# Load stage of a gated two-block kernel: row copies and slot norms to ScalarE, all context squares to GpSimd, last rows loaded unit by unit on SyncE

## The chip, the cores and the metric

The kernel runs on one core of one Trainium2 chip. The metric is the device time of one execution in microseconds (us), the median of several runs. One execution of the kernel before was also recorded by the hardware profiler; all rows shown here come from that one. Engines are named as in the profile: PE is TensorE's matmul side, PEld its weight load, DVE is VectorE, ACT is ScalarE, POOL is GpSimd, SP is SyncE, which only issues transfers.

## The reference, cut to what matters

Eight batches: `x` is 8 x 56 x 128, the context is 8 x 1500 x 128. The first of four blocks aligns each batch's 1500 context rows with its 56 normalised tokens by dynamic time warping. Its distances are what the load stage prepares:

```python
def _pairwise_euclidean(a, b):
    aa = jnp.sum(a * a, axis=-1)[:, None]
    bb = jnp.sum(b * b, axis=-1)[None, :]
    ab = a @ b.T
    return jnp.sqrt(jnp.maximum(aa + bb - 2.0 * ab, 0.0))
...
x = x + jnp.tanh(g_xattn[0]) * _L0_xattn_ref(ctx_1024, _layernorm(x, axis=-1))
x = x + jnp.tanh(g_ffn[0]) * _L0_ffn_ref(_layernorm(x, axis=-1), ...)
x = x + jnp.tanh(g_xattn[1]) * _L1_xattn_ref(_layernorm(x, axis=-1), ctx_1024, ...)
```

`a` is the context (`aa` its squared row norms), `b` the normalised tokens (`bb`). The recurrence over the cost matrix, its backtracking, a soft mixture of experts (whose 512 slot rows are first divided by their own norm, `rms_norm`), a linear cross block and a top-2 mixture follow.

## The kernel before, in words

The program is written by hand, one instruction stream for each engine, with semaphores between them; every engine runs its stream in the order of the code. Only the load stage is touched by the change. It is cut into 12 units: unit `u` is a third `t` of the 1500 context rows for a pair `q` of batches. A third is 5 chunks (TC) of 100 rows (N), so a unit is 2 batches x 5 chunks x 100 rows of 128 numbers, 512,000 bytes. `ctx_n` holds the context with the 100 rows of a chunk on partitions.

- **Loads.** SP issues, for each unit, two transfers of rows 0 to 95 of each chunk (MAIN = 96; line L361), after the two of `x` (L355); the slots `se_n` are loaded after unit 2 (L365). Rows 96 to 99 of all chunks come by eight transfers of their own, one a batch, on ACT's queue (L469), at the very start of ACT's stream; all of them count on one semaphore, `ctx_rest`.
- **PE**, per loop turn `u`: 10 transposes of the unit (L649, into three PSUM banks), the products of unit u-1 with the tokens (L663), and the turning of unit u-2's products back to rows on partitions (L674). In turn 0 it also transposes the four token tiles (L636).
- **ACT**, per turn: copies the two transposed halves of the unit out of PSUM, summing them on the way (L486, two copies), and squares the fifth chunk of each half with a running sum (L496, two squares).
- **POOL**: squares the other four chunks of both halves (POOL_SQ = 4, L439) into a ring of two buffers. Square `u` waits until the sum of unit u-2 is taken.
- **DVE**, per turn: copies the products of unit u-1 out of PSUM and adds `bb` (`rows_out`, L1043), adds `aa` to the turned products of unit u-2 and stores them on the diagonals of `prod` (`store_products`, L1067, two instructions), and sums POOL's squares of unit u (`add_squares`, L1050). In turn 5 it also takes the slots' norms (`slot_sums`, L1078, L1081) and in turn 8 scales the slots (`slots_normalised`, L1085 to L1088).

Before the loop DVE normalises the tokens (L985 to L1003) and sums their squares (L1034). After the last store the wave begins: PE transposes diagonals, ACT takes the root, and DVE runs the recurrence (first instruction L1127), one diagonal after the other.

## Time and profile before

| | us |
|---|---|
| median of 3 runs (lowest 326.25, highest 327.37) | 326.54 |
| the profiled execution's own time | 327.1 |
| its span, from first to last instruction | 325.3 |
| first transposes and first square of the load stage begin | 15.7 |
| last store of the load stage ends, the wave begins | 59.2 |
| DVE busy in the span | 213.9 |
| PE busy in the span | 223.4 |

Times within a row are counted from the start of the span. Busy time is averaged over stages with different limits, so it is the load stage's own rows that tell what bounds it.

### The profile page before, as it was taken

What the parts mean: (1) busy time and instruction counts of PE and PEld (TensorE: products, weight loads), DVE (VectorE), ACT (ScalarE), POOL (GpSimd) and SP (SyncE); (2) the same over time, 40 slices, a digit from 0 to 9 for tenths busy, and PEclk for the clock granted to TensorE, in tenths of its full rate; (3) what the DMA queues carried; (4) which work ended last, traced back from release to release, by engine and by line L of the source; (5) the groups of instructions that cost most, each with busy time, mean ns of one, the idle gap of its engine ahead of it and who ended that gap; (6) DMA issues with size and microseconds to landing.
All of it is one profiled execution on the core that took longest, in us unless ns stands there. A gap on an engine that the chain in (4) does not pass through costs nothing.

```text
span 325.3 us, 4340 instructions
## 1 busy us (share of the span) xinstructions
PE 223.4 (69%) x1315; PEld 141.3 (43%) x1315; DVE 213.9 (66%) x1039; ACT 143.2 (44%) x322; POOL 30.2 (9%) x35
## 2 busy tenths in 40 slices
PE   5099667455556443000008998999999899999996
PEld 5076333432223111000007993623333677777786
DVE  5459999899999996888888776921221452332122
ACT  4077552656655444000021755966455047434430
POOL 6076462000000000000000000000000000000000
PEclk9679997955555555555558999999999769999999
DMA  8999700600000004200000000000000000000000
GB/s 110 149 242 240 164 0 2 226 33 0 4 0 0 1 0 165 93 0 1 0 1 0 2 2 1 2 0 0 2 1 0 2 0 0 2 1 0 2 0 28
DMA packets 17916, 12.01 MB, mean 37 GB/s; under 512 B 1629, under 2 KB 15718, under 8 KB 17894
## 3 DMA queue, kind: packets, MB, share of 16 engines
q1 hardware_dynamic: 17382, 11.50, 15.6%
q10 hardware_dynamic: 512, 0.25, 0.5%
q8 instruction: 10, 0.16, 0.2%
q14 instruction: 12, 0.10, 0.1%
HBM read 11.52 MB, written 0.23 MB: 36 GB/s over the span
## 4 chain that ended last, share of the span: by engine, by line
PE 46%; DVE 40%; issue 5%; DMA 4%; ACT 3%; ACTq 1%; DVEq 0%
PE ps L929 9%; PE ps L916 8%; DVE region_w L1137 7%; DVE xsq_s L1159 6%; DVE xsq_s L1153 5%; PE ps L825 5%; PE ps L836 5%; DMA ctx_n<-in_ctx_dram 4%; PE ps L761 4%; DVE m_s L1130 3%; DVE xsq_s L1152 3%; DVE region_x L1114 3%; DVE region_d L1067 3%; DVE region_w L1127 3%; PE ps L649 2%
## 5 line engine op out<-in xcount | busy, mean ns | idle before, releaser
L750 PE MATMUL ps<-keys_x,ones 128*100 128x344 f32 x4 | 2.6, 802 | 44.5 <-ACT keys_x L549 44.5
L929 PEld LDWEIGHTS ps<-region_w,region_x 128*128 128x128 f32 x256 | 29.6, 192 | 2.2 <-issue 2.0
L618 ACT ACTIVATE region_x<-ps,b_t 128x448 f32<-128x448 f32 x32 | 20.0, 633 | 23.6 <-PE ps L916 21.2
L1137 DVE TENSOR_TENSOR_SCAN region_w<-m_s,region_w 128x100 f32<-128x100 f32 x70 | 29.7, 424 | 1.0 <-ACT region_w L519 0.6
L929 PE MATMUL ps<-region_w,region_x 128*128 128x128 f32 x256 | 29.7, 275 | 0.0
L713 PE MATMUL ps<-region_x,scaled_i 128*128 128x500 bf16 (+2 forms) x15 | 8.3, 553 | 30.3 <-ACT region_x L525 27.8
L595 ACT ACTIVATE region_d<-ps,d_inv 128x512 f32<-128x512 f32 x32 | 20.1, 684 | 16.5 <-PE ps L825 16.5
L916 PE MATMUL ps<-xt_s,region_x 128*128 128x448 f32 x64 | 25.7, 545 | 0.5 <-ACT xt_s L465 0.5
L439 POOL TENSOR_TENSOR region_x<-ctx_n 100x1024 f32<-100x1024 f32 x12 | 22.8, 1901 | 23.2 <-DVE aa_n L1050 13.8
L1159 DVE CUSTOM_DVE_ANT_0 xsq_s<-xsq_s,region_x 128x101 f32<-128x101 f32 x70 | 18.6, 266 | 6.1 <-ACT region_x L536 1.9
L1153 DVE SCALAR_TENSOR_TENSOR xsq_s<-key,keys 128x100 f32<-128x100 f32 x70 | 21.9, 313 | 0.0
L486 ACT ACTIVATE region_x<-ps 128x500 f32<-128x500 f32 x24 | 13.9, 583 | 18.3 <-PE ps L649 18.3
L525 ACT ACTIVATE region_x<-region_x,tiny 128x500 bf16<-128x500 bf16 (+2 forms) x15 | 10.2, 683 | 25.3 <-DVE region_x L1114 25.3
L750 PEld LDWEIGHTS ps<-keys_x,ones 128*100 128x100 f32 x4 | 1.0, 276 | 45.2 <-issue 45.2
L649 PE MATMUL ps<-ident,ctx_n 100*128 100x100 f32 x120 | 14.1, 271 | 9.4 <-DMA ctx_n<-in_ctx_dram 9.4
L549 ACT ACTIVATE keys_x<-keys,lane_sel 128x43 f32<-128x43 f32 x8 | 1.9, 317 | 42.1 <-DVE keys L1159 42.1
L1276 DVE SCALAR_TENSOR_TENSOR region_d<-ps,wt,region_d 128x128 f32<-128x128 f32 x24 | 6.7, 343 | 20.3 <-PE ps L929 20.2
L825 PE MATMUL ps<-region_x,region_d 56*128 56x512 f32 x64 | 18.9, 639 | 0.1
L836 PE MATMUL ps<-region_d 128*64 128x512 f32 x64 | 18.2, 617 | 0.1
L1114 DVE TENSOR_TENSOR region_x<-region_w 128x100 bf16<-128x100 f32 x70 | 18.2, 259 | 0.0
L1050 DVE TENSOR_REDUCE aa_n<-region_x 100x8 f32<-100x1024 f32 x12 | 14.4, 1200 | 5.6 <-POOL region_x L439 5.6
L1130 DVE TENSOR_TENSOR m_s<-region_w 128x100 f32<-128x100 f32 x70 | 17.9, 255 | 0.0
(183 smaller groups left out, 477.8 us busy)
## 6 DMA issues: line engine op xcount, KB each, us to landing
ctx_n<-in_ctx_dram SPq DMA_DIRECT2D x24, 240.0 KB, 6.4
region_x<-in_L_ffn_W_dram SPq DMA_DIRECT2D x1, 2048.0 KB, 9.0
w_s<-in_L_ffn_w_dram SPq DMA_DIRECT2D x2, 256.0 KB, 5.3
se_n<-n_L_ffn_slot_embeds_dram SPq DMA_DIRECT2D x1, 256.0 KB, 8.5
ctx_n<-in_ctx_dram ACTq DMA_DIRECT2D x8, 30.0 KB
x_s<-in_x_dram SPq DMA_DIRECT2D x2, 112.0 KB
out_dram<-x_s SPq DMA_DIRECT2D x4, 56.0 KB
wc_n<-in_L_xattn_W_dram SPq DMA_DIRECT2D x1, 128.0 KB
```

The costliest lines, as they stand in the source:

```text
L439: g.tensor_tensor(squares[0:N, u % 2, :, :, :], rows, rows, ALU.mult).then_inc(sq_up, 1)
L595: a.activation(h_s[:, n % NHR, :], bank(H_BANKS[n % 4]), ACT.Gelu, scale=d_inv[:, k, 2 * t + h:2 * t + h + 1]).then_inc(h_up, 1)
L649: last = T.transpose(bank(CT_BANKS[i % 3])[:, c * N:(c + 1) * N], ctx_v[0:N, 2 * q + h, TC * t + c, :], ident[0:N, 0:N])
L825: T.matmul(bank(H_BANKS[n % 4]), disp_t[SP * h:SP * h + S, t, k * P:(k + 1) * P], xw_s[SP * h:SP * h + S, t, :], start=True, stop=True).th ...
L836: last = T.matmul(ps[SP * h:SP * h + SP, t % 2, :], comb_t[:, k, at:at + SP], h_s[:, n % NHR, :], start=(k == 0), stop=(k == KS - 1))
L916: T.matmul(bank(n % 3)[:, 0:B * S], ew1_s[:, e, q * P:(q + 1) * P], tokens(xt_s[:, :]), start=True, stop=True).then_inc(eh_ps, 1)
L929: last = T.matmul(dst, ht_s[:, e % 2, q, t * P:(t + 1) * P], ew2_s[:, e, q, :], start=(q == 0), stop=(q == Q - 1))
L1114: v.tensor_tensor(side_r[:, ring(s), :], cost[:, s, 1:R], cost[:, s, 0:N], ALU.subtract).then_inc(gap_up, 1)
L1130: v.tensor_tensor(m_s[:, s % 3, :], cost[:, s, 1:R], cost[:, s, 0:N], ALU.min).then_inc(wave_m, 1)
L1137: v.tensor_tensor_scan(cost[:, s + 1, 1:R], m_s[:, s % 3, :], cost[:, s + 1, 1:R], cost[:, s + 1, 0:1], ALU.min, ALU.add).then_inc(wave_r, 1)
L1153: v.scalar_tensor_tensor(below[:, i % 2, 1:R], key4[:, :], keys[:, s + 1:s + 2], key4[:, :], ALU.is_lt, ALU.mult).then_inc(below_up, 1)
L1159: v.tensor_tensor_reduce(hit[:, i % 2, :], below[:, i % 2, :], move_w[:, s, :], 1.0, 0.0, ALU.add, ALU.max, keys[:, s:s + 1]).then_inc(key ...
```

## The change

The eight transfers on ACT's queue are gone: SP issues for each unit two transfers of rows 0 to 95 and two of rows 96 to 99, and PE and POOL wait for all four of their unit. POOL squares all five chunks, and DVE's sum takes all five. ACT no longer squares the fifth chunk; it copies the products out with `bb` as its bias (`rows_out`), takes the slots' squares, sums and root in its turn 5, and scales the slots in its turn 9. DVE keeps the sums, the diagonal stores and, in its turn 7, two small instructions on the 128 x 4 slot scales. The token sums count on a semaphore of their own, `bb_up`.

```diff
@@ sync
             for u in range(UN):
                 t, q = unit(u)
-                for b in (2 * q, 2 * q + 1):
-                    sp.dma_start(ctx_v[0:MAIN, b, TC * t:TC * t + TC, :],
-                                 ctx_in[b, TN * t:TN * t + TN, :].rearrange("(c p) d -> p c d", p=N)[0:MAIN, :, :])\
-                      .then_inc(ctx_part[u], 16)
+                for p0, p1 in ((0, MAIN), (MAIN, N)):
+                    for b in (2 * q, 2 * q + 1):
+                        sp.dma_start(ctx_v[p0:p1, b, TC * t:TC * t + TC, :],
+                                     ctx_in[b, TN * t:TN * t + TN, :].rearrange("(c p) d -> p c d", p=N)[p0:p1, :, :])\
+                          .then_inc(ctx_part[u], 16)
@@ gpsimd
-                if u == 0:
-                    pool.wait_ge(ctx_rest, 16 * B)
-                pool.wait_ge(ctx_part[u], 32)
+                pool.wait_ge(ctx_part[u], 64)
...
-                rows = ctx_v[0:N, 2 * q:2 * q + 2, TC * t:TC * t + POOL_SQ, :]
+                rows = ctx_v[0:N, 2 * q:2 * q + 2, TC * t:TC * t + TC, :]
                 g.tensor_tensor(squares[0:N, u % 2, :, :, :], rows, rows, ALU.mult).then_inc(sq_up, 1)
@@ scalar
-            for b in range(B):
-                act.dma_start(ctx_v[MAIN:N, b, :, :],
-                              ctx_in[b, :, :].rearrange("(c p) d -> p c d", p=N)[MAIN:N, :, :]).then_inc(ctx_rest, 16)
...
+            def rows_out(u):
 
                 t, q = unit(u)
...
+                act.wait_ge(prod_ps, u + 1)
+                if u == 0:
+                    act.wait_ge(bb_up, TT)
+                if u >= 2:
+                    act.wait_ge(turned_ps, 2 * (u - 1))
+                a.activation(rows_s[:, u % 2, :], bank(PROD_BANKS[u % 2])[:, 0:TN], ACT.Identity,
+                             bias=bb_n[:, q:q + 1]).then_inc(rows_up, 1)
+
+            for u in range(UN + 1):
+                if u < UN:
+                    context_out(u, 0)
+                    context_out(u, 1)
                 if u == 0:
                     act.wait_ge(xt_ps, TT)
                     a.activation(xt_s[:, :], bank(7), ACT.Copy, scale=-2.0).then_inc(xt_up, 2)
-                norms(u)
...
+                if u >= 1:
+                    rows_out(u - 1)
+                if u == 5:
+
+                    act.wait_ge(se_in, 16)
+                    for k in range(KS):
+                        a.activation(se_t[:, k * D:(k + 1) * D], se_n[:, k, :], ACT.Square,
+                                     accum_out=se_sq[:, k:k + 1]).then_inc(se_sum, 1)
+                    act.wait_ge(se_sum, KS)
+                    a.activation(se_r[:, :], se_sq[:, :], ACT.Sqrt, scale=1.0 / D).then_inc(se_root, 1)
+                if u == 9:
+                    act.wait_ge(se_inv, 1)
+                    for k in range(KS):
+                        a.activation(se_n[:, k, :], se_n[:, k, :], ACT.Copy, scale=se_r[:, k:k + 1]).then_inc(se_up, 1)
@@ tensor
-                if i == 0:
-                    pe.wait_ge(ctx_rest, 16 * B)
                 if h == 0:
-                    pe.wait_ge(ctx_part[u], 32)
+                    pe.wait_ge(ctx_part[u], 64)
@@ vector
             for u in range(UN + 2):
-                if 1 <= u <= UN:
-                    rows_out(u - 1)
                 if u >= 2:
                     store_products(u - 2)
                 if u < UN:
                     add_squares(u)
-                if u == 5:
-                    slot_sums()
-                if u == 8:
-                    slots_normalised()
+                if u == 7:
+                    slot_scales()
```

On DVE, in turns 4 and 5 of the loop (the first unit's sum of turn 4, then turn 5 with the slots), the kernel before has:

```order
L1050 TENSOR_REDUCE aa_n<-region_x 100x2x4
L1043 TENSOR_SCALAR region_x<-ps,bb_n 128x500
L1067 TENSOR_TENSOR region_d<-ps,aa_n 100x2x3x56
L1067 TENSOR_TENSOR region_d<-ps,aa_n 100x2x2x56
L1050 TENSOR_REDUCE aa_n<-region_x 100x2x4
L1078 ISA junk_v,se_sq<-se_n 128x128
L1078 ISA se_sq 128x1
L1078 ISA junk_v,se_sq<-se_n 128x128
L1078 ISA se_sq 128x1
```

The changed kernel has on DVE, in turns 6 and 7 with the slots' scales at the end (L1041 is the sum that was L1050, L1057 the store that was L1067):

```order
L1041 TENSOR_REDUCE aa_n<-region_x 100x2x5
L1057 TENSOR_TENSOR region_d<-ps,aa_n 100x2x3x56
L1057 TENSOR_TENSOR region_d<-ps,aa_n 100x2x2x56
L1041 TENSOR_REDUCE aa_n<-region_x 100x2x5
L1065 TENSOR_SCALAR se_r<-se_r 128x4
L1066 RECIPROCAL se_r<-se_r 128x4
```

The row copy has left DVE's turn, the sum has 10 rows of 128 instead of 8, and of the slot work only the two instructions on 128 x 4 scales are left.

On SP the kernel before issues at its start:

```order
L355 DMA x_s<-in_x_dram 56x4x128 x2
L361 DMA ctx_n<-in_ctx_dram 96x5x128 x6
L365 DMA se_n<-in_L_ffn_slot_embeds_dram 128x4x128
L361 DMA ctx_n<-in_ctx_dram 96x5x128 x18
L367 DMA w_s<-in_L_ffn_w_dram 128x512
```

The changed kernel's SP begins with these rows, and the pair of pieces then repeats for units 3 to 11 before the weights (ACT issues none):

```order
L353 DMA x_s<-in_x_dram 56x4x128 x2
L360 DMA ctx_n<-in_ctx_dram 96x5x128 x2
L360 DMA ctx_n<-in_ctx_dram 4x5x128 x2
L360 DMA ctx_n<-in_ctx_dram 96x5x128 x2
L360 DMA ctx_n<-in_ctx_dram 4x5x128 x2
L360 DMA ctx_n<-in_ctx_dram 96x5x128 x2
L360 DMA ctx_n<-in_ctx_dram 4x5x128 x2
L364 DMA se_n<-in_L_ffn_slot_embeds_dram 128x4x128
```

The 4-row pieces of all eight batches have moved from the front of ACT's queue to behind their own unit's 96-row pieces on SP: 48 transfers for the context on one queue where 24 were on it and 8 on another.

## Rows read from the trace of the kernel before

**Rows 1.** The page: span, and PE's granted clock in tenths in 40 slices.

```profile
span 325.3 us, 4340 instructions
...
PEclk9679997955555555555558999999999769999999
```

**Rows 2.** The chain that ended last, first 62 us: start, length, what.

```profile
3.58 12.11 DMA ctx_n<-in_ctx_dram
...
15.72 1.93 PE ps L649 x10
```

**Rows 3.** ACT's transfers, line L469: duration min/median/max in ns; who waited for them.

```profile
L469 ACTq DMA_DIRECT2D ctx_n<-in_ctx_dram x8: 261/343/553, 0.7 to 3.6; - x8
...
  PE ps L649: 9.4, 1
```

**Rows 4.** SP's transfers of the context, line L361, in the whole span.

```profile
L361 SPq DMA_DIRECT2D ctx_n<-in_ctx_dram x24: 399/1000/3364, 2.3 to 32.0; - x24
...
DMA to landing us min/median/max: 4.7/6.4/12.5
```

**Rows 5.** Unit 0's second piece alone, line L361, issued at 2.8 us.

```profile
DMA to landing us min/median/max: 10.5/10.5/10.5
```

**Rows 6.** Windows: busy time of PE, PEld, DVE, ACT, POOL, then granted clock, DMA share, GB/s (two queries).

```profile
2.50:15.50 13.00, 3.83 (x18) 3.53 (x17) 7.09 (x27) 4.07 (x8) 3.93 (x10) 0.79 1.13 152
16.00:32.00 16.00, 16.00 (x114) 11.33 (x113) 11.84 (x16) 11.72 (x50) 11.40 (x7) 0.87 1.12 241
...
40.00:50.00 10.00, 6.80 (x50) 3.90 (x50) 9.93 (x18) 5.09 (x24) 5.57 (x3) 1.00 0.01 0
```

**Rows 7.** Groups by line and shape, 20 to 58 us: busy, mean ns, idle before.

```profile
L439 POOL TENSOR_TENSOR region_x<-ctx_n 100x1024 f32<-100x1024 f32 x10 | 19.0, 1903 | 14.0 <-DVE aa_n L1050 13.8
...
L1050 DVE TENSOR_REDUCE aa_n<-region_x 100x8 f32<-100x1024 f32 x11 | 13.2, 1198 | 0.0
L486 ACT ACTIVATE region_x<-ps 128x500 f32<-128x500 f32 x22 | 12.7, 582 | 11.5 <-PE ps L649 11.5
...
L1043 DVE TENSOR_SCALAR region_x<-ps,bb_n 128x500 f32<-128x500 f32 x12 | 8.8, 731 | 2.4 <-PE ps L663 2.2
```

**Rows 8.** PE in order of time, 23.2 to 31.2 us: start, length.

```profile
23.68 1.02 PE L649 MATMUL ps<-ident,ctx_n 100*128 100x100 f32 x10
24.64 1.06 PE L663 MATMUL ps<-region_x,xt_s 128*64 128x500 f32 x4
...
26.18 1.02 PE L649 MATMUL ps<-ident,ctx_n 100*128 100x100 f32 x10
```

**Rows 9.** POOL in order of time, 15 to 48 us, two queries.

```profile
15.76 5.95 POOL L439 TENSOR_TENSOR region_x<-ctx_n 100x1024 f32<-100x1024 f32 x3 [9.14 <-DMA ctx_n<-in_ctx_dram]
...
34.45 1.99 POOL L439 TENSOR_TENSOR region_x<-ctx_n 100x1024 f32<-100x1024 f32 x1 [0.85 <-DVE aa_n L1050]
...
42.62 1.89 POOL L439 TENSOR_TENSOR region_x<-ctx_n 100x1024 f32<-100x1024 f32 x1 [0.83 <-DVE aa_n L1050]
45.35 1.89 POOL L439 TENSOR_TENSOR region_x<-ctx_n 100x1024 f32<-100x1024 f32 x1 [0.84 <-DVE aa_n L1050]
```

**Rows 10.** DVE around the slot work and at the stage's end, in order of time.

```profile
34.20 0.28 DVE L1078 CUSTOM_DVE_ANT_0 junk_v<-se_n 128x128 f32<-128x128 f32 x1
...
34.62 1.98 DVE L1078 CUSTOM_DVE_ANT_0 junk_v<-se_n 128x128 f32<-128x128 f32 x1
...
45.09 0.17 DVE L1085 TENSOR_SCALAR se_r<-se_r 128x4 f32<-128x4 f32 x1
...
45.50 2.41 DVE L1088 TENSOR_SCALAR se_n<-se_n,se_r 128x128 f32<-128x128 f32 x4
...
58.07 1.09 DVE L1067 TENSOR_TENSOR region_d<-ps,aa_n 100x336 f32<-100x336 f32 x2 [0.39 <-PE ps L674]
```

**Rows 11.** DVE at the start, in order of time, first and last of the token work.

```profile
8.46 0.49 DVE L985 BATCH_NORM_STATS2 stats<-x_s 128x6 f32<-128x128 f32 x2 [2.27 <-DMA x_s<-in_x_dram]
...
12.07 0.08 DVE L1034 DVE_READ_ACCUMULATOR2_ANT bb_n<- 128x1 f32 x1
```

More of the change, by code:

```diff
@@ L79, in gated_stack @@
     START_WARM = 10
-    POOL_SQ = 4
     with ExitStack() as stack:
@@ L92, in gated_stack @@
         region_x = sb("region_x", [P, B * L])
-        squares = region_x[:, 3536:3536 + 4 * POOL_SQ * D].rearrange("p (r h c d) -> p r h c d", r=2, h=2, d=D)
+        squares = region_x[:, 3536:3536 + 4 * TC * D].rearrange("p (r h c d) -> p r h c d", r=2, h=2, d=D)
         ctx_t = region_x[:, 7072:7072 + RINGC * TN].rearrange("p (r n) -> p r n", n=TN)
@@ L298, in gated_stack @@
         se_root = sem("se_root")
+        se_inv = sem("se_inv")
         g_in = sem("g_in")
@@ L487, in context_out @@
                              accum_out=csum_g[:, 2 * q + h, t:t + 1]).then_inc(ctx_up, 1)
-            def norms(u):
+            def rows_out(u):
                 t, q = unit(u)
-                for h in range(2):
-                    c = TC * t + POOL_SQ
-                    if nsq[0] >= 2:
-                        act.wait_ge(aa_act, nsq[0] - 1)
-                    a.activation(junk_a[0:N, nsq[0] % 2, :], ctx_v[0:N, 2 * q + h, c, :], ACT.Square,
-                                 accum_out=aa_n[0:N, lane(2 * q + h, c):lane(2 * q + h, c) + 1]).then_inc(aa_act, 1)
-                    nsq[0] += 1
-            for u in range(UN):
-                context_out(u, 0)
-                context_out(u, 1)
+                act.wait_ge(prod_ps, u + 1)
[9 more added lines that the diff above has]
+                    context_out(u, 1)
                 if u == 0:
@@ L1049, in add_squares @@
                 dve.wait_ge(sq_up, u + 1)
-                v.tensor_reduce(aa_v[0:N, 2 * q:2 * q + 2, 1 + TC * t:1 + TC * t + POOL_SQ], squares[0:N, u % 2, :, :, :],
+                v.tensor_reduce(aa_v[0:N, 2 * q:2 * q + 2, 1 + TC * t:1 + TC * t + TC], squares[0:N, u % 2, :, :, :],
                                 AX.X, ALU.add).then_inc(aa_pool, 1)
@@ L1070, in store_products, with slot_scales @@
                                     ALU.add).then_inc(prod_up, 1)
-            def slot_sums():
-                dve.wait_ge(se_in, 16)
-                for k in range(KS):
-                    if k >= 2:
-                        dve.wait_ge(dve_c, done[0] - 1)
-                    mark(v.tensor_tensor_reduce(junk_v[:, k % 2, :], se_n[:, k, :], se_n[:, k, :], 1.0, 0.0,
-                                                ALU.mult, ALU.add, se_sq[:, k:k + 1]))
-                dve.wait_ge(dve_c, done[0])
-                v.tensor_scalar(se_r[:, :], se_sq[:, :], 1.0 / D, None, ALU.mult).then_inc(se_sum, 1)
-            def slots_normalised():
+            def slot_scales():
                 dve.wait_ge(se_root, 1)
                 link(v.tensor_scalar(se_r[:, :], se_r[:, :], RMS_EPS / D ** 0.5, None, ALU.max))
-                link(v.reciprocal(se_r[:, :], se_r[:, :]))
-                for k in range(KS):
-                    v.tensor_scalar(se_n[:, k, :], se_n[:, k, :], se_r[:, k:k + 1], None, ALU.mult).then_inc(se_up, 1)
+                v.reciprocal(se_r[:, :], se_r[:, :]).then_inc(se_inv, 1)
             dve.wait_ge(dve_c, done[0])
```

22 lines of the change are left out of this document (4 added, 18 removed).

## The prediction

> **What bounds the kernel now.** I read the chain that ended last first. Until 15.7 us it is a transfer, then PE, then DVE to 59.2 us, where the wave begins [rows 2, 10]. Everything behind the wave's start is untouched, so the question is when the last store of the load stage ends: 58.07 + 1.09 = 59.16 us now [rows 10].
>
> The stage starts late because of the eight 4-row transfers on ACT's queue. The row to see is the last of them, 12.11 us in flight from 3.58, ending at 15.69; PE's first transpose starts at 15.72 and waited 9.4 us for that line [rows 2, 3]. Unit 0's own pieces were there at 2.75 + 10.5 = 13.2 us [rows 5]. While both queues worked the transfers moved 152 GB/s, later, with SP alone, 241 [rows 6].
>
> Once running, PE needs 2.50 us a unit (23.68 to 26.18) [rows 8], but the unit's beat in the middle is 45.35 - 42.62 = 2.73 [rows 9]: there DVE is busy 9.93 of 10 us and PE 6.80 [rows 6]. DVE's beat holds a row copy of 0.73, two stores of 1.09 together and a sum of 1.20 (they overlap a little) [rows 7, 10]. So DVE sets the beat. Twice it stops for the slots. In turn 5 four squares run from 34.20; the third takes 1.98 where the first took 0.28, and it ends just behind POOL's square of 34.45 to 36.44 [rows 9, 10]. In turn 8 the slots' work runs from 45.09 to 45.50 + 2.41 = 47.91, with POOL's square ending at 47.24 inside it [rows 9, 10]. That is about 2.8 us each, most of it waiting until POOL's square is done.
>
> **The change, part by part.**
>
> *Start.* The eight 4-row transfers leave ACT, 24 small ones join SP. Unit 0 is complete when the sixth transfer on SP has landed. From issues: SP begins unit 0 at 2.3; two large ones at 0.40, the line's least [rows 4], and two small ones at 0.34, as on ACT [rows 3], end at 3.8; plus 4.7, the fastest landing [rows 4]: 8.5. From bytes: x and unit 0 are 741 KB, at 152 GB/s from 2.5 us [rows 6] that is 7.4 us. The other end is 13.2, if unit 0's large pieces come no earlier than now [rows 5]. I take **9.0**, since ACT's queue, which the slow pieces shared their way with, is empty: 6.7 us earlier than 15.7.
>
> *POOL's square.* 1.90 us for 1024 numbers a partition [rows 7]; 1280 give 2.38 at the same pace, at least 1.90 if all were fixed cost, at most 1.99 x 1.25 = 2.49 by the slowest row [rows 9]. Three back to back took 5.95 us, so the gap between two is (5.95 - 3 x 1.90)/2 = 0.13 [rows 7, 9]. POOL's beat is **2.50**, with no slack beside PE's 2.50. POOL is two units ahead (two buffers), which covers DVE's jitter, not its own beat. The row says 1.86 ns a number. The Trainium skill ("GPSIMD Engine Reference", section on elementwise side-by-side cycle accounting) speaks against giving this engine more elementwise work, with 4497 ns for 2048 numbers; by that page 1280 would take 2.81 (estimate), the beat would be 2.94 and the sum 5.3 us longer, 317.3. No row of this trace is that slow, the measurement decides.
>
> *DVE.* Loses the row copy (0.66 to 0.73), its sum grows from 1.20 to 1.50 by elements [rows 7]; the beat is 2.73 - 0.70 + 0.30 = **2.33**, hidden under 2.50. Its slot work of 2 x 2.8 us falls to two instructions of 0.17 [rows 10]. Whether these 4-number ones wait for POOL no row shows: 0.4 if not, up to two squares, 4.8, if each waits, less the slack of 0.17 a unit. I take 0.4, nearest to the row of 45.09.
>
> *ACT.* Per unit two copies with sums, about 1.24, plus a row copy of 0.58 [rows 7]: 1.8 of 2.5. It loses the two squares. The slots cost it once four squares and a root, and once four scalings; even at the price of a 500-column copy with its sum (0.62) that is 2.5 and 2.3 us, made up in four turns at 0.7 of slack. Cover: PE's three transpose banks and four rings. If the cover failed, 2.5 us at most would show twice. I take 0. DVE waits for ACT's root only in turn 7, ACT for DVE's inverse only in turn 9, two turns later each.
>
> *Loads behind unit 0.* A unit is 512 KB, 2.12 us at 241 GB/s [rows 6], under 2.50. SP issues four transfers a unit, 2 x 0.40 + 2 x 0.34 = 1.5 us [rows 3, 4]; the large ones' median of 1.0 us and most of 3.36 [rows 4] I read as waiting for room in the queue, since the same shape also went in 0.40. The weights and small tensors leave SP as before, when the loads end.
>
> *New wait at the start.* Now POOL squares only after DVE has normalised the tokens (12.15) [rows 11]. In the change the tokens' stats start at 6.2 to 6.6 at the earliest, when DVE's setup and x are there; the work to 12.15 took 3.7 us, so it ends at about 10.2 and lies under POOL's first square (9.0 to 11.4) and perhaps its second. The same kinds of instruction waited in turns 5 and 8 [rows 10]. The price is 0 if it slips through, up to 2.3 if it waits for both squares, since add_squares(0), queued behind it on DVE, frees POOL's third square; I take 1.3. The Trainium skill ("SBUF — State Buffer", section "Who interferes with whom") states this rule: a DVE instruction with two SBUF inputs or in a two-port mode and a GpSimd instruction that reads SBUF shut each other out, and tensor_reduce never takes part. By that rule the wait falls due whenever the two overlap; the trace agrees, with 1.98 and 2.41 beside a square [rows 9, 10] and sums at an unchanged 1.20 [rows 7].
>
> *Tail.* After POOL's last square: sum 1.50, store of unit 10 1.0, turning half a unit 0.3, store of unit 11 1.1: 3.9.
>
> **Sum.** 9.0 + 12 x 2.50 + 1.3 + 0.4 + 3.9 = 44.6 us for the last store's end, against 59.16: 14.5 us earlier. The profiled execution's own time is 327.1 (span 325.3 and 1.8 around it) [rows 1]; 327.1 - 14.5 = 312.6. Its median neighbours are 0.56 lower (326.54), so the forecast is **312.0 us**. As a cross-check: 6.7 for the start, 12 x 0.23 = 2.8 for the beat, 2 x 2.8 for the slots, 1.2 for PE at half clock (10 transposes took 1.93 at the start, 1.02 later [rows 2, 8]), less 1.7 for the new waits: 14.6.
>
> One term has no place of its own: the granted clock falls to half in some slices behind the wave (the dips in PE's row [rows 1]). Their place can shift with an earlier start. At the half level (1.2 of 2.4 GHz) ten transposes cost 0.9 us more [rows 2, 8]; I allow 1.5 us either way.
>
> **Rivals.**
>
> *Slow start stays.* The early 152 GB/s is not ACT's queue's doing. Unit 0 lands at 13.2; the token work is then done, no lock: 13.2 + 30 + 0.4 + 3.9 = 47.5, 314.9 us. For it: unit 0's large pieces took 10.5 us though issued early. Against: the rate rose when ACT's pieces were through.
>
> *GpSimd sets a longer beat.* Square at 2.49 + 0.13 and both scale instructions waiting: 12 x 0.12 + 4.4 = 5.8 more, 317.8. For it: POOL goes from 76% of the beat to all of it. Against: the row at 1.90 is steady. The Trainium skill ("GPSIMD Engine Reference", the same section) would put this mechanism at 317.3 (estimate).
>
> *All covers hold and the start is early.* Unit 0 at 7.4, no lock, DVE's small ones free: 41.7, 309.1.
>
> *SP's issuing becomes the bound, in part.* If a large issue costs its median 1.0 itself and a small one 0.34, the loads leave SP 8.2 us later than now (the last is issued at 32.0 and takes a median of 1.0 [rows 4]), at 41.2, land at 47.6 (6.4 [rows 4]); from the last unit's arrival to the last store are 6.4 (a turn of PE, then products, copy, turning and store): 54.0, 321.4.
>
> *Slower than before.* The same place, but a small transfer costs SP as much as a large one, 1.0: 24 more us, last issue ended at 57.0, landed 63.4, end 69.8, 337.2. It turns the sign from (59.16 - 6.4 - 6.4 - 33.0)/24 = 0.56 us a small issue; ACT's took 0.26 to 0.55, median 0.34 [rows 3], just under.
>
> **How the numbers follow.** Forecast 0.54 (309.8 to 314), slow start 0.16, GpSimd beat 0.12, all covers hold 0.08, SP in part 0.05, slower 0.04, no change within 0.3% (about what a measurement of this kernel can tell from none) 0.01, if the end of the load stage were given back by the wave. The range 308.5 to 318 takes in the first four, 0.90 less what the clock dips push out. Faster 0.95, same 0.01, slower 0.04.
>
> **What would show it.** First transpose at about 9; POOL's squares 2.38 long and back to back; DVE with small idle times before its sums, their releaser POOL; a token instruction of DVE at 8 to 12 us stretched to 1 or 2 us; no idle of PE in turns 6 and 10 for ACT; last store ending at 44 to 45. I am wrong if unit 0 lands after 12, if SP's issues of small pieces take over 0.5, or if PE runs at half clock in the middle of the stage.

## The result, and the profile after

The changed kernel takes **312.43 us** (median of 4 runs, 311.89 to 314.79) beside 326.95 of the kernel before on the same chip; the ratio is 0.957, with a 95% interval of 0.952 to 0.963. The forecast was 312.0. The sum is right, but in the profiled executions two parts of it, the load stage and the rest, are off by 3.3 us each, with opposite signs, and the rest of this document is about those two. The profiled execution took 312.5 us; its span is 14.57 us shorter than that of [rows 1].

| | before | after | forecast of after |
|---|---|---|---|
| unit 0 in place, first square of POOL | 15.76 | 7.73 | 9.0 |
| last square of POOL ends | 52.67 | 43.08 | 40.7 |
| last store of the load stage ends | 59.16 | 47.92 | 44.6 |
| from there to the end of the span | 266.15 | 262.82 | 266.15 |

The load stage ended 11.24 us earlier and not 14.5; the rest, which no line of the change touches, gave 3.33 us.

The page of after: span, and PE's granted clock in tenths in 40 slices, beside [rows 1].

```profile
span 310.7 us, 4306 instructions
...
PEclk9579999555555555555559999999999999999999
```

The second digit, 5, is the first thing to see: the clock is at half in the second slice (7.8 to 15.5 us), now in the middle of the first units. The last dip of [rows 1], the 7 and 6 behind the middle of the 9s, is gone.

PE of after in order of time, 2 to 22 us: start, length, what, idle before.

```profile
7.70 1.08 PE L649 MATMUL ps<-ident,ctx_n 100*128 100x100 f32 x10 [1.78 <-DMA ctx_n<-in_ctx_dram]
10.18 0.73 PE L638 MATMUL ps<-ident,xn_s 128*128 128x128 f32 x2 [1.41 <-DVE xn_s L1003]
12.85 0.73 PE L638 MATMUL ps<-ident,xn_s 128*128 128x128 f32 x2 [1.93 <-DVE xn_s L1003]
13.37 1.87 PE L649 MATMUL ps<-ident,ctx_n 100*128 100x100 f32 x10
15.18 1.94 PE L663 MATMUL ps<-region_x,xt_s 128*64 128x500 f32 x4
17.04 1.93 PE L649 MATMUL ps<-ident,ctx_n 100*128 100x100 f32 x10
...
20.47 1.02 PE L649 MATMUL ps<-ident,ctx_n 100*128 100x100 f32 x10
```

Unit 0 is there at 7.70 where [rows 2] had 15.72. Then PE waits twice for DVE's tokens, and the second unit starts only at 13.37, 5.67 us after the first. The unchanged ten transposes take 1.87 and 1.93 there, 1.02 later.

DVE of after, 5 to 22 us.

```profile
7.64 2.74 DVE L1003 TENSOR_SCALAR xn_s<-x_s,mv,fac 128x128 f32<-128x128 f32 x2
...
10.50 2.55 DVE L1003 TENSOR_SCALAR xn_s<-x_s,mv,fac 128x128 f32<-128x128 f32 x2
...
20.54 1.14 DVE L1057 TENSOR_TENSOR region_d<-ps,aa_n 100x336 f32<-100x336 f32 x2 [3.83 <-PE ps L674]
```

POOL of after, 2 to 48 us.

```profile
7.73 2.32 POOL L436 TENSOR_TENSOR region_x<-ctx_n 100x1280 f32<-100x1280 f32 x1 [1.10 <-DMA ctx_n<-in_ctx_dram]
10.39 2.32 POOL L436 TENSOR_TENSOR region_x<-ctx_n 100x1280 f32<-100x1280 f32 x1 [0.34 <-DMA ctx_n<-in_ctx_dram]
15.48 4.78 POOL L436 TENSOR_TENSOR region_x<-ctx_n 100x1280 f32<-100x1280 f32 x2 [2.77 <-DVE aa_n L1041]
23.14 2.32 POOL L436 TENSOR_TENSOR region_x<-ctx_n 100x1280 f32<-100x1280 f32 x1 [2.88 <-DVE aa_n L1041]
25.66 2.32 POOL L436 TENSOR_TENSOR region_x<-ctx_n 100x1280 f32<-100x1280 f32 x1 [0.20 <-DVE aa_n L1041]
...
38.30 4.78 POOL L436 TENSOR_TENSOR region_x<-ctx_n 100x1280 f32<-100x1280 f32 x2 [0.32 <-DVE aa_n L1041]
```

Read the last two fences together. A pair of normalising instructions takes 0.60 us where nothing is in the way, as a run below shows. Here the first of each pair ends only when a square does (10.05 and 12.71), and the pair 0.33 later: 7.64 + 2.74 = 10.38 and 10.50 + 2.55 = 13.05. This is the new wait at the start that the forecast priced at 1.3; I call it the start lock. POOL then loses time twice, not once: 2.77 us before its third square, for the sum that is queued behind the tokens, and 2.88 before its fifth, for a sum that is queued behind a store, which waits 3.83 us for PE's turning at 19.91. From 25.66 on the squares start 2.50 us apart, in step with PE, whose turns follow each other without a pause from 13.37.

PE's clock in two stretches of after (the columns are those of [rows 6]).

```profile
8.80:18.90 10.10, 6.79 (x28) 4.30 (x29) 7.87 (x15) 4.14 (x12) 6.86 (x4) 0.50 1.20 212
19.00:48.00 29.00, 26.49 (x195) 16.05 (x195) 26.78 (x39) 21.35 (x62) 19.84 (x9) 1.00 0.59 132
```

So PE's turns from 8.8 to 18.9 us were at the half level (1.2 of 2.4 GHz).

DVE of after at the stage's end, beside the last of [rows 10].

```profile
44.01 1.46 DVE L1041 TENSOR_REDUCE aa_n<-region_x 100x10 f32<-100x1280 f32 x1
45.38 1.09 DVE L1057 TENSOR_TENSOR region_d<-ps,aa_n 100x336 f32<-100x336 f32 x2
46.83 1.09 DVE L1057 TENSOR_TENSOR region_d<-ps,aa_n 100x336 f32<-100x336 f32 x2 [0.36 <-PE ps L674]
```

Now the untouched part. PE at the end of the soft mixture, after and then before: from the eight products with w_s to the first products of 448 columns the same instructions run.

```profile
243.27 1.16 PE L857 MATMUL ps<-w_s,region_d 128*128 128x128 f32 x8 [0.78 <-DVE region_d L1198]
...
251.66 3.27 PE L916 MATMUL ps<-xt_s,region_x 128*128 128x448 f32 x8 [0.37 <-ACT xt_s L462]
```

```profile
255.17 1.59 PE L857 MATMUL ps<-w_s,region_d 128*128 128x128 f32 x8 [0.78 <-DVE region_d L1224]
...
266.83 3.27 PE L916 MATMUL ps<-xt_s,region_x 128*128 128x448 f32 x8 [0.49 <-ACT xt_s L465]
```

8.39 us after, 11.66 before: 3.27 of the 3.33 us. In the kernel before, the clock was at half in this stretch, as this window of it shows (granted clock 0.50); in after it is at 1.00 from 165 to 311 us.

```profile
256.00:265.70 9.70, 9.55 (x39) 8.25 (x39) 6.00 (x26) 1.71 (x7) 0.00 (x0) 0.50 0.01 2
```

### The profile page after: what moved, and what is told of

It is laid out like the page before. It is cut to its first block, busy times and chain, and to the rows that moved or that the text cites. A ratio compares the mean times of both kernels' runs of the same rounds, so it can differ in the third digit from the quotient of the medians.

```text
span 310.7 us, 4306 instructions
## 1 busy us (share of the span) xinstructions
PE 219.1 (71%) x1315; PEld 136.9 (44%) x1315; DVE 208.6 (67%) x1014; ACT 146.8 (47%) x298; POOL 35.3 (11%) x35
## 4 chain that ended last, share of the span: by engine, by line
PE 48%; DVE 43%; issue 5%; ACT 3%; POOL 0%; DVEq 0%; POOLq 0%
PE ps L929 9%; PE ps L916 8%; DVE region_w L1111 7%; DVE xsq_s L1133 6%; DVE xsq_s L1127 5%; PE ps L825 5%; PE ps L836 5%; PE ps L761 4%; DVE m_s L1104 3%; DVE xsq_s L1126 3%; DVE region_x L1088 3%; PE ps L663 3%; PE ps L649 3%; DVE region_w L1101 3%; DVE region_d L1057 2%
## 5 line engine op out<-in xcount | busy, mean ns | idle before, releaser
L436 POOL TENSOR_TENSOR region_x<-ctx_n 100x1280 f32<-100x1280 f32 x12 | 27.9, 2322 | 8.6 <-DVE aa_n L1041 6.7
L527 ACT ACTIVATE region_x<-region_x,tiny 128x500 bf16<-128x500 bf16 (+2 forms) x15 | 10.2, 683 | 24.9 <-DVE region_x L1088 24.9
L825 PE MATMUL ps<-region_x,region_d 56*128 56x512 f32 x64 | 18.9, 639 | 0.1
L713 PEld LDWEIGHTS ps<-region_x,scaled_i 128*128 128x128 bf16 x15 | 1.6, 104 | 36.5 <-ACT region_x L527 36.5
L1041 DVE TENSOR_REDUCE aa_n<-region_x 100x10 f32<-100x1280 f32 x12 | 17.5, 1462 | 0.0
L1057 DVE TENSOR_TENSOR region_d<-ps,aa_n 100x336 f32<-100x336 f32 (+1 forms) x24 | 13.7, 649 | 4.5 <-PE ps L674 4.2
```

The lines of the kernel that those rows point to most:

```text
L436: g.tensor_tensor(squares[0:N, u % 2, :, :, :], rows, rows, ALU.mult).then_inc(sq_up, 1)
L825: T.matmul(bank(H_BANKS[n % 4]), disp_t[SP * h:SP * h + S, t, k * P:(k + 1) * P], xw_s[SP * h:SP * h + S, t, :], start=True, stop=True).th ...
```

## The experiments

All times are in us. "Last store" is the end of the load stage's last store, "rest" what lies between it and the end of the span; before has 59.16 and 266.15, after 47.92 and 262.82. Each comes from one profiled execution of its kernel. A ratio is to the kernel before, measured beside it on the same chip. "PE's fourth turn" is the start of its transposes of unit 3: 23.68 in before [rows 8], 20.47 in after. From there to the last store are 35.48 in before and 27.45 in after.

**The two parts alone.** The loads alone: the kernel before with the new transfers on SP and none on ACT.

```diff
-                for b in (2 * q, 2 * q + 1):
-                    sp.dma_start(ctx_v[0:MAIN, ...
+                for p0, p1 in ((0, MAIN), (MAIN, N)):
+                    for b in (2 * q, 2 * q + 1):
+                        sp.dma_start(ctx_v[p0:p1, ...
-            for b in range(B):
-                act.dma_start(ctx_v[MAIN:N, b, :, :], ...
```

> The kernel before with the new loads alone (4-row pieces per unit on SP, none on ACT); squares, row copies and slots stay where they were. Theory of two separate gains: the first transpose comes at 7.7 us as in the changed kernel, but DVE still sets a beat of 2.73 us a unit and still stops twice for the slots, and POOL's first squares shut out DVE's token work at the start. The first product comes near 13 us instead of 20.1, so the last store ends at 52 to 53 (59.2 before, 47.9 changed) and the time falls by 6 to 7 us, to about 320. Rival one, the loads are all of it: last store near 48 and about 315. Rival two, the early start is eaten by DVE's beat: last store at 57 or later, less than 2 us gained.

Measured: 318.13, ratio 0.972 (0.967 to 0.976); unit 0 at 7.20, last store 54.95, rest 263.27. PE's fourth turn in this run:

```profile
19.16 1.02 PE L642 MATMUL ps<-ident,ctx_n 100*128 100x100 f32 x10
```

Unit 0 came 8.5 us earlier, the fourth turn 4.5 and the last store 4.2, two to three less than expected. So half of the early start is gone before the fourth turn: PE's second unit waits for the tokens until 12.15, and its first three sets of ten transposes take 1.93, 1.87 and 1.87, the half level's length. From the fourth turn on it is 35.8 us, as in before: DVE's beat and its two slot stops (1.98 and 2.41 us) remained.

The work alone: the kernel after with the transfers of the kernel before.

> The changed kernel with the old loads (4-row pieces of all batches first, on ACT's queue); all moved work stays moved. Theory of two separate gains: start at 15.7 us as before, tokens long done, so nothing is shut out; then PE's beat of 2.50 a unit and no stop for the slots. First product at 20.1 where the changed kernel has 15.2, so the last store ends near 52.8 and the time is about 320, 6 us under the kernel before. If the loads were all of the gain: 59 and 326. If the work were all of it: 48 and 315.

Measured: 316.30, ratio 0.969 (0.964 to 0.974); unit 0 at 15.62, last store 50.86, rest 263.00. Its fourth turn:

```profile
23.41 1.02 PE L657 MATMUL ps<-ident,ctx_n 100*128 100x100 f32 x10
```

The last store is 8.3 us earlier, more than expected, and 8.0 of these come behind the fourth turn (27.45 from there). So each part is worth something by itself, the loads in front of the fourth turn, the work behind it. The two make 12.5 together where the whole change made 11.24: 8.0 behind the fourth turn there too, but 3.2 at it and not 4.5. PE's second unit starts at 13.37 there and at 12.15 with the loads alone, whose squares are shorter (1.90 for 2.32). That the longer squares are the reason is likely and not shown; the start also differs between executions, as a run below shows.

**The lock at the start.** The first square waits until the tokens are done.

```diff
+                if u == 0:
+                    pool.wait_ge(bb_up, TT)
                 pool.wait_ge(ctx_part[u], 64)
```

> The changed kernel, but POOL's first square waits until DVE has summed the tokens' squares. Theory of the lock: DVE's four normalisations took 5.3 us in the changed kernel because two squares shut them out (1.2 when alone), and PE's products waited for them; without that the tokens are done near 9.9 us, the first product comes at 11 to 12 instead of 15.2, and the last store ends at 43.5 to 45 instead of 47.9: 3 to 4 us faster than the changed kernel, about 309. Rival, PE's half clock until 19 us is what holds the first units, not the tokens: last store at 46 to 47.5, at most 1.5 us gained. Rival, POOL's later first square makes POOL the bound: last store at 47 or later, nothing gained.

Measured: 310.72, ratio 0.952 (0.946 to 0.957); last store **44.55**, rest 262.79. POOL of this run at the start, and PE's fourth turn, which waits for unit 3 to land:

```profile
9.90 12.15 POOL L438 TENSOR_TENSOR region_x<-ctx_n 100x1280 f32<-100x1280 f32 x5 [3.29 <-DVE bb_n L1036]
```

```profile
17.01 1.08 PE L651 MATMUL ps<-ident,ctx_n 100*128 100x100 f32 x10 [1.37 <-DMA ctx_n<-in_ctx_dram]
```

The tokens took 0.60 us a pair again and were done at 8.95. The first square starts 2.2 us later than in after, and the last ends 3.4 earlier. But this edit took two things away: the lock, and the half clock, since the clock stayed full from 5.4 us on. Which of them the 3.4 us are is the question of a later run. The same with more warming on PE (26 for START_WARM; a warming product is one that nobody needs, put in to keep PE at work):

> As the run before, with 26 instead of 10 warming products of PE ahead of the loads, so that PE has no idle time until unit 0 has landed. Theory: after the lock is gone the half clock from about 9 to 19 us is the next term; at full clock the first turns of PE take 2.5 instead of 4 to 4.5 us. The last store ends 1 to 2 us earlier than in the run before. Rival, POOL's chain of 12 squares at 2.45 sets the end anyway: no difference over 0.5 us. Rival, the extra products delay the first transposes: later by 0.5 to 2.

Measured: 308.94, ratio 0.946 (0.941 to 0.950); last store 44.00, rest 263.01. The half clock that this run was to remove was gone already in the run before, so its theory could not be tried. The warming products held unit 0's transposes back to 9.70, and still the end came 0.55 earlier, as PE's fourth turn did (16.46, again on landing): the start of PE's first unit is not what binds any more.

**What DVE lost.** The slots' work back on DVE in the kernel after (DVE's slot_sums and slots_normalised in turns 5 and 8, as before; ACT keeps the root).

> The kernel after, but the slots' squares, scale and four normalising multiplications stand on DVE again (in turns 5 and 8), as in the kernel before; ACT keeps only their root. Theory (DVE's two-input and scaling instructions wait beside POOL's square, and POOL now squares nearly without a pause): the slot instructions stretch to about 2 to 2.5 us each time, DVE falls behind, and the last store of the load stage ends 3 to 5 us later than the 47.92 of the kernel after, at 51 to 53; time 315.5 to 317.5. Rival (the waiting was the price of DVE's own beat of 2.73, and with the row copies gone DVE's slack takes it in): the last store ends within 1 us of 47.92, time 312 to 313.5.

Measured: 319.20 (315.97 to 320.02), ratio 0.976 (0.970 to 0.982); last store 50.98, rest 265.75. DVE and PE of this run, and its clock in one stretch far behind:

```profile
9.99 0.60 DVE L994 TENSOR_SCALAR xn_s<-x_s,mv,fac 128x128 f32<-128x128 f32 x2
...
27.58 2.39 DVE L1059 CUSTOM_DVE_ANT_0 junk_v<-se_n 128x128 f32<-128x128 f32 x1
...
38.69 2.83 DVE L1069 TENSOR_SCALAR se_n<-se_n,se_r 128x128 f32<-128x128 f32 x4
```

```profile
10.92 1.87 PE L640 MATMUL ps<-ident,ctx_n 100*128 100x100 f32 x10
...
17.14 1.02 PE L640 MATMUL ps<-ident,ctx_n 100*128 100x100 f32 x10
```

```profile
247.00:257.00 10.00, 9.85 (x41) 8.55 (x41) 5.61 (x25) 1.71 (x7) 0.00 (x0) 0.50 0.01 2
```

The two waits are back, as long as a whole square. The last store is only 3.06 later, the least that was expected, but by luck of the start. Up to turn 5 the code is that of after, and yet the lock cost one square here and not two: the second square began at 10.43, after 0.88 of waiting for its unit, and the second pair of tokens slipped in ahead of it (9.99 to 10.59). PE's second unit started at 10.92 and not 13.37, and the fourth turn was 3.3 earlier than in after, although PE was at the half level until 14.6. From the fourth turn on it is 33.84 us against 27.45, so the slots on DVE cost 6.4. The time is above the expectation by another cause: the half clock at the end of the soft mixture, which this profile has again, as the kernel before has.

The row copies back on DVE in the kernel after:

> The kernel after, but the row copies stand on DVE again. Theory (DVE's beat is the sum of its instructions): 0.70 of row copy, 1.15 of stores and 1.46 of sum make about 3.0 to 3.2 us a unit, over POOL's and PE's 2.50; from the fourth unit on that is 0.5 to 0.7 a unit, so the last store of the load stage ends 4 to 6 us later than 47.92, at 52 to 54, and the time is 316.5 to 319. Rival (the instructions overlap enough, and DVE stays hidden under POOL's 2.45): within 1 us of 47.92, time 312 to 313.5.

Measured: 317.31, ratio 0.972 (0.967 to 0.976); last store 52.98, rest 262.46. DVE of this run, one beat:

```profile
28.64 0.74 DVE L1029 TENSOR_SCALAR region_x<-ps,bb_n 128x500 f32<-128x500 f32 x1
...
31.62 0.73 DVE L1029 TENSOR_SCALAR region_x<-ps,bb_n 128x500 f32<-128x500 f32 x1
```

31.62 - 28.64 = 2.98 a unit, and POOL idles 0.65 to 0.67 before each square. The start is like that of after (fourth turn at 20.09), so with the long sums in place the row copy is worth 5.06 us of the stage, 5.4 from the fourth turn on. DVE has no room for both within PE's 2.50.

**The slots' load.** The kernel of the 308.94 with 18 warming products and the load of the slots behind unit 5 on SP, not unit 2.

```diff
-                if u == 2:
+                if u == 5:
                     sp.dma_start(se_n[:, :, :], ...
```

> The kernel with the first square behind the tokens, with 18 warming products in front (10 in the kernel after, 26 in the run before this one), and with the load of the slots moved from behind unit 2 to behind unit 5 on SP (ACT's squares of them from turn 5 to 6, DVE's scales from 7 to 8). Theory: the first transposes start when unit 0 lands, at about 8.1; unit 3 no longer arrives behind the slots, so that PE's fourth turn starts at about 15.6 instead of 16.46 or 17.01, and the last store ends at about 43.0 (44.00 and 44.55 in the two runs before); time 307.5 to 308.5. Rival (POOL, which squares back to back from 9.9 on, at 2.45 a unit sets the end: 9.9 + 12 x 2.45 + 4.3 = 43.6): the last store ends at 43.6 to 44.0, time 308.5 to 309.

Measured: **308.83**, ratio 0.948 (0.943 to 0.952); last store 44.06, rest 263.00. The rival came true. PE's fourth turn did start at 14.99, but the wait went to the unit that now follows the slots, and POOL, back to back from 9.90, ended its last square at 39.40, as it had in the run before (39.42). PE at the unit behind the slots, then DVE and POOL around DVE's slot scales:

```profile
23.66 1.08 PE L651 MATMUL ps<-ident,ctx_n 100*128 100x100 f32 x10 [0.88 <-DMA ctx_n<-in_ctx_dram]
```

```profile
33.65 0.70 DVE L1067 TENSOR_SCALAR se_r<-se_r 128x4 f32<-128x4 f32 x1
```

```profile
27.10 9.69 POOL L438 TENSOR_TENSOR region_x<-ctx_n 100x1280 f32<-100x1280 f32 x4
```

The scaling of 4 numbers takes 0.70 here. Four squares in 9.69 start 2.46 apart, (9.69 - 2.32) / 3, so the third ends at 27.10 + 2 x 2.46 + 2.32 = 34.34, and the scaling ends at 34.35. In after the same instruction took 0.16: it came at 35.41, in the gap that POOL had there, between squares that end at 35.48 and start at 35.66. So this small instruction waits too, and its price is what is left of the square.

**The half clock behind the wave.** The kernel before with 15 more warming products around PE's idle times in front of the stretch.

```diff
             mean_and_bias(1)
+            keep_warm(4, 0)
             by_hidden(TT - 1)
+            keep_warm(5, 0)
             second_layer(TT - 1)
+            keep_warm(6, 0)
```

> The kernel before, load stage untouched, with 15 more of its warming products on PE around the last unit's second layer in the soft mixture (4 before, 5 within, 6 behind), where PE's short idle times of 0.36 and 0.78 us stand before the stretch at half clock of 255.7 to 266.0 in its profile. It asks whether the 3.3 us by which the rest of the program became shorter is that stretch, and not other work. Theory (the half clock is all of it): with PE kept at work the granted clock stays full behind 255, the stretch from PE's eight products of 128x128 to its products of 448 columns is 8.4 to 9 us instead of 11.66, and the time falls by 2 to 3 us, to 324 to 325.5 beside 327.3. Rival (the clock falls whatever stands in the gap, or the products take the time that they save): the clock is at half there again, time within 1 us of the kernel before.

Measured: 326.09 (325.62 to 327.80, 12 runs), ratio 1.001 (0.998 to 1.004); last store 60.88, rest 265.01.

```profile
256.00:268.00 12.00, 10.87 (x79) 9.15 (x78) 6.57 (x27) 3.44 (x12) 0.00 (x0) 1.00 0.01 1
```

```profile
257.88 1.06 PE L857 MATMUL ps<-w_s,region_d 128*128 128x128 f32 x8
...
267.40 3.27 PE L919 MATMUL ps<-xt_s,region_x 128*128 128x448 f32 x8 [0.37 <-ACT xt_s L465]
```

The clock is at 1.00 and the stretch takes 9.52 us, of which 1.3 are warming products, so in this profile the theory holds and the rest is 1.14 shorter. The total is not: this execution lost 1.7 us in the load stage, and the median of 12 runs did not move. With the products' own time only 1.1 us could have come of it, and the interval is 1 us wide either way. As a remedy it has shown no worth; for the cause it is half an answer, and the table below the other half.

**Lock or clock at the start?** The kernel after with its lock, and PE kept at work through it.

```diff
-    START_WARM = 10
+    START_WARM = 17
...
                     for t in range(TT):
+                        if t == 0:
+                            keep_warm(6, CT_BANKS[2])
+                        if t == 2:
+                            keep_warm(8, CT_BANKS[2])
                         transpose_tokens(1, t)
```

> The kernel after, with its lock at the start kept (the first square is not delayed), but PE kept at work through it: 17 warming products in front (10 in the kernel after), 6 more behind unit 0's transposes and 8 more between the two halves of the token transposes, where PE waits 1.41 and 1.93 us for DVE. It asks how much of the 3.4 us that the run with the first square behind the tokens gave back was the lock itself and how much PE's half clock of 8.74 to 18.98 us, which that run also lost. Theory (the clock is the larger part): the tokens are still done at about 13.0 and the second turn of PE starts at about 13.4, but the turns behind it are at full clock, the fourth starts at about 17.9 (20.47 in the kernel after), POOL's fifth square at about 20.6 (23.14), and the last store ends at about 45.4; time 309.5 to 310.5. Rival (the lock alone sets it, through POOL's third square that waits for DVE's first sum): the last store ends within 0.5 us of 47.92, time 312 to 313.

Measured: 310.93, ratio 0.950 (0.946 to 0.953); last store **44.94**, rest 264.18. Clock, PE and POOL of this run:

```profile
8.00:19.00 11.00, 11.00 (x96) 8.70 (x94) 9.44 (x17) 6.36 (x18) 8.00 (x4) 1.00 1.20 220
```

```profile
12.99 1.02 PE L649 MATMUL ps<-ident,ctx_n 100*128 100x100 f32 x10
...
17.49 1.02 PE L649 MATMUL ps<-ident,ctx_n 100*128 100x100 f32 x10
```

```profile
14.80 4.78 POOL L436 TENSOR_TENSOR region_x<-ctx_n 100x1280 f32<-100x1280 f32 x2 [2.52 <-DVE aa_n L1045]
20.18 2.32 POOL L436 TENSOR_TENSOR region_x<-ctx_n 100x1280 f32<-100x1280 f32 x1 [0.59 <-DVE aa_n L1045]
```

The lock is there in full (the tokens took 2.63 and 2.60 us a pair, POOL waits 2.52 before its third square). The second wait, 2.88 in after, is 0.59. The last store is 2.98 earlier than in after, of which up to 0.5 is this execution's own earlier start (first square at 7.25). Without lock and half clock it was 44.55. So of the 3.4 us about 2.5 to 3 are the half clock, and 0.4 to 0.9 the lock itself. PE's turns say the same: the second started at 12.99 and 13.37, nearly alike, the fourth at 17.49 and 20.47. The lock is cheap at full clock because without it the fourth turn waits for unit 3 anyway, until 17.01. What brought the half clock is not shown. PE kept at work throughout did not get it, so idle time is the suspect, but in after the clock fell at 8.74, when PE had waited 1.78 us for unit 0; the 1.41 and 1.93 us of the lock came behind that. With the square delayed PE had waited 1.61 there, and the clock stayed.

The same idea on the kernel before, 48 warming products in front in place of 10:

> The kernel before with 48 warming products in front in place of 10, so that PE works until unit 0 arrives at 15.7; nothing else. It asks what part of the shorter start is clock (PE ran at half from 9.97 to 20.21 there) and what part the earlier transfers. Theory (the clock costs the second turn's start only, since DVE sets the beat behind it): first transposes at 15.7, first products at about 19.0 in place of 20.10, the last store 0.5 to 1.2 us earlier than 59.16, time 325 to 326. Rival (the half clock carries through all of the stage): the last store 2 us or more earlier, time under 324.5.

Measured: 323.99 (322.88 to 325.24), ratio 0.988 (0.984 to 0.992); last store 58.68, rest 264.58. The first products came at 18.31, 1.8 earlier, but behind DVE's first slot stop PE ran at half clock from 36.4 to 43.2, and the stage gained 0.48. The time agrees with the rival, the stage nearly with the theory. In the profiles the rest gained another 1.57, its half clock being shorter (the table below); how the 3.7 us of the medians are shared is open.

**Removing the lock without delaying the square.** In all kernels above DVE's addition for the keys (L1013 in after) stands ahead of the tokens and takes 2.4 to 3.0 us. Here it goes to the idle time before the last store.

```diff
-    START_WARM = 10
+    START_WARM = 18
...
-            link(v.tensor_scalar(key4[:, :], key_row[:, :], lane4[:, 0:1], None, ALU.add))
...
             for u in range(UN + 2):
+                if u == UN + 1:
+                    link(v.tensor_scalar(key4[:, :], key_row[:, :], lane4[:, 0:1], None, ALU.add))
```

> The kernel after with DVE's one addition of 128x100 numbers for the keys (2.61 to 5.64, 3.03 us, beside POOL's fills that end at 5.57) moved from the start to the idle time ahead of the last unit's store, and with 18 warming products in front in place of 10; the first square is not delayed. Theory (the tokens were late behind that one instruction, and only therefore met POOL's first squares): x lands at about 4.5, the tokens are normalised from 5.7 to 7.4, ahead of the first square at 7.4; the second turn of PE starts at about 9.8, the squares run without a long pause from 7.4, and what bounds then is the loads (last unit at about 36.1): the last square ends at 38.5 to 39, the last store at 42.9 to 43.5, time 307.3 to 308.3, under the 308.8 and 308.9 of the two best so far. Rival (PE's turns follow the loads, and the end follows PE's last turn by 7.5 to 8 us as in the two best runs): the last store ends at 44.0, time 308.5 to 309. A second rival (the products of the tokens with themselves, which read two operands, are shut out by the first square in their turn): they end behind 9.7 and POOL's third square starts 1 us or more late.

Measured: 310.15 (308.80 to 312.29), ratio 0.953 (0.948 to 0.957); last store 44.31, rest 264.13. DVE, then PE of this run:

```profile
5.84 0.86 DVE L1003 TENSOR_SCALAR xn_s<-x_s,mv,fac 128x128 f32<-128x128 f32 x2
...
6.76 0.61 DVE L1003 TENSOR_SCALAR xn_s<-x_s,mv,fac 128x128 f32<-128x128 f32 x2
...
7.49 2.42 DVE L1033 CUSTOM_DVE_ANT_0 junk_v<-xn_s 128x128 f32<-128x128 f32 x1
...
42.68 0.24 DVE L1071 TENSOR_SCALAR key<-key_row,lane 128x100 f32<-128x100 f32 x1
```

```profile
13.12 1.08 PE L649 MATMUL ps<-ident,ctx_n 100*128 100x100 f32 x10 [0.88 <-DMA ctx_n<-in_ctx_dram]
...
16.77 1.08 PE L649 MATMUL ps<-ident,ctx_n 100*128 100x100 f32 x10 [0.93 <-DMA ctx_n<-in_ctx_dram]
```

The keys' addition takes 0.24 us when POOL is quiet, so its 3 us were the same wait, behind POOL's fills: in after it runs from 2.61 to 5.64, and three fills of POOL without a gap from 1.84 to 5.58. The tokens are normalised before the first square; one of their products with themselves is shut out instead (2.42), at no cost that shows. What binds then is the loads: PE and POOL wait for units 2 and 3. The theory's mechanism held, its gain did not: 44.31 and not 42.9 to 43.5. The stage is as long as with the delayed square, as the first rival said (44.0). The time does not beat 308.8: this profile has a short half clock in its rest.

**The clock behind 180 us, over all profiles.**

| kernels | clock at half between 180 us and the last 2 us of the span, for | rest |
|---|---|---|
| after and six of the runs (318.13, 316.30, 310.72, 308.94, 317.31, 308.83) | none | 262.46 to 263.27 |
| three runs (310.93, 323.99, 310.15) | 3.4 | 264.13 to 264.58 |
| the slots on DVE; the kernel before | 10.2 | 265.75, 266.15 |

The run with 15 more warming products (none at half, 265.01) has these products in its rest. The rest goes with this stretch and not with where the load stage ends: the same rest of about 263 stands behind a last store at 44.00 and at 54.95.

## Why the prediction was right, by two errors

*The start, 9.0.* The mechanism held, unit 0 was there at 7.7. The estimate by bytes (7.4) came nearest, but by luck: it took the 152 GB/s of before. GB/s of after in 40 slices of 7.77 us:

```profile
GB/s 152 209 211 222 152 2 257 13 1 0 3 0 2 0 74 197 0 1 0 0 1 2 2 0 0 2 0 1 2 0 1 2 0 0 2 0 0 2 0 31
```

The first slice holds 152 x 7.77 = 1,180 KB, moved from about 2.5 us on, so the rate was some 220 GB/s, and more than the 741 KB of x and unit 0 had come by then. With the transfers on ACT put back unit 0 is at 15.62 again, so the slow start was their doing, and the rival of the slow start is out.

*POOL's square and beat, 2.38 and 2.50.* Right: 2.32 for 1280 numbers (at most 2.42, beside an instruction of DVE), 1.81 ns a number. Back to back they start 2.45 apart. In after it is PE that sets the 2.50: POOL waits 0.16 to 0.20 us before its squares from the sixth to the tenth. The rival of a longer GpSimd beat is out. With it goes what the Trainium skill ("GPSIMD Engine Reference", section "Elementwise — side-by-side cycle accounting") would have made of it, 2.81 by its figure (an estimate).

*DVE's and ACT's shares.* Right: sums at 1.46, the slots on ACT in 1.5 and 1.3 us with no wait of PE for them; the two runs that moved work back to DVE took 6.4 and 5.4 us longer from PE's fourth turn on. The slot scales were priced at 0.4; they took 0.34, by the luck of arriving in a gap (0.70 for the first in another run), and the bound of two squares was the right kind of bound. Behind the fourth turn the change gave 35.48 - 27.45 = 8.0 us, near what the forecast's cross-check has for it: 2.8 for the beat of all units and 5.6 for the slots, less 0.4.

*SP's issuing.* Both rivals are out: the last context issue ended at 31.4 us. Yet a sign of being wrong that the forecast named came true: of each unit's two small transfers the second took SP 0.30 to 0.31 us, but the first 0.39 to 1.44, on average 0.6, over its 0.5. So the length of an issue is not its price; the same shape went in 0.30.

*The start lock, 1.3, is the step that failed.* Its mechanism was there: four instructions, two squares waited for, tokens done at 13.05 and not 10.2. What was missing is what PE does meanwhile. The sum has no term for it, and its cross-check counted 1.2 us as gained because PE would no longer start at half clock; instead PE ran at half from 8.8 to 18.9, turned unit 0 late, and POOL waited a second time, 2.88. From POOL's first to its last square the forecast had 31.7 us (12 x 2.50 + 1.3 + 0.4), measured are 35.35, 3.65 more; 2.5 to 3 of these are the clock. In PE's terms: the fourth turn came 3.2 us earlier than before, where the cross-check has 6.7 + 1.2 - 1.3 = 6.6 for the start. Part of this belongs to the execution: with the same code in front the lock took one square in the run with the slots on DVE, and the fourth turn came 3.3 us earlier than in after. How many of the executions behind the medians look like one or the other no run shows. The Trainium skill ("SBUF — State Buffer", section "Who interferes with whom") had the lock itself right: here a normalising pair goes from 0.60 to 2.74 beside a square, and a sum stays at 1.46.

*The tail, 3.9.* Mis-sized: 4.84, since DVE began storing unit 9, in step with PE, just before POOL's last square ended at 43.08, and began its last sum 0.93 later. With the start 1.27 early that makes 44.6 - 1.27 + 3.65 + 0.94 = 47.92.

*The clock behind the wave, priced at 0 with 1.5 either way.* Mis-sized: 3.3. The row was seen, and the forecast took the dip to be shifted; it vanished. The same idle times of PE (0.36 and 0.78 us) stand ahead of the stretch in before and after, so they alone don't decide it. Filling them kept the clock full in one profile and moved no median. What makes it fall in some executions stays open. The Trainium skill ("TensorE: Matmul & The Clock Gate", section "What's actually happening") says that the same kernel meets the gate at another point from run to run; the rows above fit that, and no run here shows why.

The forecast of 312.0 was thus 3.3 too early for the stage and 3.3 too late for the rest, and three of its signs did not come: the squares are not back to back, DVE's sums never wait for POOL (POOL waits for them, and the stores ahead of them for PE), and the last store ended at 47.92, not at 44 to 45. PE at half clock inside the stage was named as a sign of being wrong, and it was there; the number came right all the same, by luck. In these two profiles the gain of the change itself is about 11 us, and the rest is the clock's.

## What to carry to other kernels

When a transfer is brought forward, ask which two engines now work at the same time that did not before, and then what a third engine that waits for them does: here the lock cost under 1 us at full clock, and the half clock in the same stretch 2.5 to 3 more. Products that nobody needs, put where PE would wait, or the start put in another order, brought 1.5 to 3.6 us on top of the change by the medians; the 1.5 is within the noise (its interval of 0.946 to 0.953 meets that of after, 0.952 to 0.963). When a forecast fits, still compare the stages: two errors of 3.3 us hid in a sum that was right to 0.4. And compare between fixed points: from PE's fourth turn to the last store five of these kernels take the same 27.5 us as after, so that point tells the change's own gain from a start that differs between executions.

## What the runs showed of the hardware

An addition of 128x100 numbers on DVE takes 0.24 us alone and 3.03 beside three fills of POOL that follow each other without a gap; it ends at 5.64, just behind the last of them (5.58). A scaling of 4 numbers a partition, 0.16 in a gap, took 0.70 beside a square. I had not expected either of so small an instruction, nor of a fill, which only writes. The forecast's rule named only GpSimd instructions that read. One number a partition did not wait: an instruction of the same kind on 128x1 took 0.15 at 2.31 in after, inside a fill (1.84 to 3.43). Whether the tokens lose one square or two was decided by a few tenths of a microsecond: with POOL's first square at 7.2, a second one at 10.43 let the second pair through, at 9.93 and 10.13 (two other runs) it did not. PE's clock at half in a stretch far behind the edit made 3.3 us of difference between two kernels with the same instructions there. A granted clock of 1.00 at the very start of a profile may be no reading at all: in the run with the slots on DVE it stands for 7.20 to 14.50, where ten transposes take 1.93 and 1.87 as at the half level, and the first entry of the clock in that trace is at 14.63.
